# A vision tower's k parts issued by ScalarE, its sums multiplied at a step set for each batch, and fill products in the last group norm

## What was changed

The first batch's k parts: the three DMAs of the leading part of k's first half leave SyncE's queue and are issued by ScalarE, right behind the stage that makes it. NORMAL, the step of the sums' multiplication, becomes a list by batch, and MOVES shifts two of the three kinds of DMA ahead of it. In the last batch TensorE makes products that nobody reads ahead of GM, GV and WO0 (FILL), and the warming products ahead of the first row maximum go from 4 to 10. In the group norm the deviation is made in three operations where there were four, EPS is added elsewhere, and WO0 starts on the first half of z_high. Many steps in the tables move, and so do the lists of stages that VectorE and ScalarE take a step later.

```diff
-    "RV0": (17, 18, 18, 18), "RK1": 15, "A00": 25, "Y0": 28, "KV0": 23, "RV1": (18, 19, 21), "A02": 26, "A03": 26,
-    "A11": 30, "KV1": 23, "A12": 31, "A01": 25, "A10": 28, "Y1": 33, "WO0": (39, 40), "GM": 36, "A13": 31, "HU": 45,
+    "KT0": (20, 21), "RV0": (18, 18, 20), "KT1": 22, "RK1": (18, 18, 19), "Y0": 28, "KV0": 24, "A00": 25, "A02": 26,
+    "RV1": 21, "KV1": 24, "A03": 26, "A11": 29, "A12": 31, "A10": 28, "A01": 25, "Y1": (32, 33), "WO0": 40,
+    "GM": 36, "HU": (44, 45), "WO1": 41, "A13": 31, "H0": 49, "GV": 37, "U1": (46, 47, 48), "H1": 49, "Q0": 50,
...
+FILL = {"GM": 4, "GV": 3, "WO0": 10}
...
-OVER_LAG, NORMAL, MOVES = 7, 50, [0, 4, 9]
+OVER_LAG, NORMAL, MOVES = 7, [60, 52, 52, 54], [2, 5, 9]
...
-REP = [27, 2]
-V_COPY = [47, 0]
-V_COPY_FIRST = [-47, -38]
+REP = [29, 6]
+V_COPY = [47, 1]
+V_COPY_FIRST = [-40, -38]
...
-WARM, WARM_AGAIN = 9, 4
+WARM, WARM_AGAIN = 9, 10
...
-        if it >= 0 and t == NORMAL:
+        if 0 <= it < B and t == NORMAL[it]:
             out.append((t, "NM", it, WHOLE))
...
                 for i, part in (0, 0), (1, 0), (0, 1), (0, 2), (1, 1), (1, 2):
+                    if half == part == 0 and i:
+                        continue
...
-                    for a in range(2):
-                        at = slice((2 * i + a) * P, (2 * i + a + 1) * P)
-                        for k in range(KC):
-                            count = 2 * KC * n + KC * a + k
+                    for k in range(KC):
+                        for a in range(2):
+                            at = slice((2 * i + a) * P, (2 * i + a + 1) * P)
+                            count = 2 * KC * n + 2 * k + a
                             if mine(count, of):
                                 if n == len(pairs) - 1 and a == k == 0 and low_ready:
                                     low_ready()
+                                if n == a == 0 and k == 1 and second_ready:
+                                    second_ready()
...
+                if begin and b == B - 1:
+                    for _ in range(FILL.get(name, 0)):
+                        mm(o, split[:, 0, 0, 0, 0:P], split[:, 0, 0, 0, :], True, True)
...
-                        pe.wait_ge(z_high, KC * (b + 1))
-                    tokens_out(key, z, rwo, int(name[2]), mine, lambda: pe.wait_ge(z_done, KC * (b + 1)))
+                        pe.wait_ge(z_high, KC * b + 1)
+                    tokens_out(key, z, rwo, int(name[2]), mine, lambda: pe.wait_ge(z_done, KC * (b + 1)),
+                               lambda: pe.wait_ge(z_high, KC * (b + 1)))
...
+                    if name == "FK0" and b == 0:
+                        act.wait_ge(first_part, 2)
+                        for g in range(PARTS):
+                            if K_PART[g] == 0:
+                                act.dma_start(kr[g:KR:PARTS, 0:HH, :], split[:, 1, 0, 0, :]).then_inc(rep[0], 16)
...
+                    vlink(nc.vector.tensor_tensor(gvar[:, :], gmv[:, :, 0], bank(key)[:, 0:KC], ALU.subtract))
+                    for ft in range(KC):
+                        nc.vector.scalar_tensor_tensor(out=gd[:, ft:ft + 1], in0=gvar[:, ft:ft + 1], scalar=gvar[:, ft:ft + 1],
+                                                       in1=gmv[:, ft, 1:2], op0=ALU.mult, op1=ALU.add).then_inc(g_dev, 1)
                     inc_drained(nc.vector.tensor_scalar(gmu[:, :], bank(key)[:, 0:KC], -1.0, None, ALU.mult), key)
-                    wait_drained(dve, key)
-                    vlink(nc.vector.tensor_tensor(gvar[:, :], gmv[:, :, 0], gmu[:, :], ALU.add))
-                    vlink(nc.vector.tensor_tensor(gvar[:, :], gvar[:, :], gvar[:, :], ALU.mult))
-                    nc.vector.tensor_tensor(gd[:, :], gvar[:, :], gmv[:, :, 1], ALU.add).then_inc(g_dev, 1)
```

More of the change, by code:

```diff
@@ L86 @@
 AT_OPEN = {
-    "FQ0": 3, "FK0": 4, "FQ1": 5, "FK1": 7, "FV0": 8, "FV1": 16, "SQ0": 3, "SK0": 6, "SQ1": 15, "SK1": 16, "XS": 6,
+    "FQ0": 3, "FK0": 4, "FQ1": 5, "FK1": 10, "FV0": 14, "FV1": 15, "SQ0": 4, "SK0": 13, "SQ1": 28, "SK1": 34,
+    "XS": 5,
 }
 AT_FIRST = {
-    "FQ0": (-20, -19), "FK0": (-18, -16, -16), "FQ1": (-14, -13, -11), "FK1": (-10, -8), "FV0": (-7, -5, -4, -3),
-    "FV1": (-4, -3, -2, -1), "SQ0": -14, "SK0": -12, "SQ1": -3, "SK1": -3,
+    "FQ0": (-19, -18), "FK0": (-17, -16, -15), "FQ1": (-13, -12, -11), "FK1": (-10, -8), "FV0": (-7, -5, -4, -3),
+    "FV1": (-4, -3, -2, -1), "SQ0": -15, "SK0": -13, "SQ1": -8, "SK1": -2,
 }
@@ L94 @@
 END = [
[L95 to L103, removed]
+    (B - 1, "VT0/0/4 VT0/1/4"), (B - 2, "U1"), (B - 1, "VT0/2/4"), (B * NG - 1, "NR"), (B - 2, "H0"),
+    (B - 1, "VT0/3/4 VT1"), (B - 2, "H1"), (B - 1, "OP0 OP1/0/2 OP1/1/2 LA"), (B - 2, "H2 H3 Q0 Q1 H4 H5"),
@@ new lines @@
+    (B - 1, "HT0"), (B - 2, "Q2 Q3"), (B - 1, "HT1 RQ0 RK0 RK1/0/2 RK1/1/2 RV0 KT0 KT1 RV1 A00 A01 KV0"),
+    (B - 1, "KV1 SS A02 A03"), (B - 2, "Q4"), (B - 1, "RQ1 Y0 A10 A11 A12/0/2 A12/1/2"), (B - 2, "H6 Q5"),
+    (B - 1, "A13"), (B - 2, "H7"), (B - 1, "Y1"), (B - 2, "Q6"), (B - 1, "GM GV GZ WO0 WO1 LB"), (0, "CW"),
+    (B - 2, "Q7"), (0, "CS"), (B - 1, "HU0 HU1"), (B - 2, "V0/0/2 V0/1/2"), (0, "CN"), (B - 1, "U1"), (B - 2, "V1"),
+    (0, "CT"), (B - 1, "H0 H1 H2"), (0, "CU"), (B - 1, "H3 H4 H5 H6"), (0, "CH"),
@@ L104 @@
+    (B - 1, "H7 Q0 Q1 Q2 Q3 Q4 Q5 Q6 Q7"), (0, "CQ"), (B - 1, "V0 V1"), (0, "CV"),
 ]
 AT_LAST = {
[5 rows of a table removed]
-}
-VECTOR_BEHIND = ("A10", "FK0", "FQ1", "FV0", "H1", "H2", "H4", "H7", "HU0", "HU1", "KV1", "Q0", "Q1", "Q2", "Q3", "Q5", "RQ0", "RV0", "SK0", "SQ1", "SS", "WO0", "Y1")
-SCALAR_BEHIND = ("A02", "A10", "A12", "FK0", "KT0", "KV0", "LB", "OP0", "Q0", "Q4", "Q5", "Q6", "RQ0", "RQ1", "RV0", "SK0", "SQ0", "V1", "WO0", "WO1")
[4 rows of a table added]
+}
+VECTOR_BEHIND = ("A10", "FK0", "FQ1", "FV0", "H1", "H2", "H4", "H5", "H6", "HU0", "HU1", "KT1", "KV1", "Q0", "Q1", "Q2", "Q3", "Q5", "Q7", "RK0", "RQ0", "RV0", "SK1", "SQ0", "SQ1", "SS", "XS", "Y1")
@@ L116 @@
+SCALAR_BEHIND = ("A01", "A11", "A12", "FK0", "KT0", "KV0", "LB", "OP0", "Q0", "Q4", "Q5", "RK0", "RQ0", "RQ1", "RV0", "SK0", "SQ0", "V1", "WO0")
 VALUES_FIRST, VALUES_BEHIND = (), (2, 6, 10)
 PAIRS = ("VT", "HT", "HU")
+FILL = {"GM": 4, "GV": 3, "WO0": 10}
 CLS_START = {"C0": 28, "C1": 33, "C2": 36, "C3": 40, "C4": 44}
@@ L124 @@
 MOVED = NG // 2
-OVER_LAG, NORMAL, MOVES = 7, 50, [0, 4, 9]
+OVER_LAG, NORMAL, MOVES = 7, [60, 52, 52, 54], [2, 5, 9]
 MT_EARLY = 6
-REP = [27, 2]
-V_COPY = [47, 0]
-V_COPY_FIRST = [-47, -38]
+REP = [29, 6]
+V_COPY = [47, 1]
+V_COPY_FIRST = [-40, -38]
 REST_LOAD, CLASS_NORM = 5, 25
-W_SPLIT = [-62, -62, -57, 29, 34, 34, 35, 37, 38, 42]
-X_LOAD = 61
-WARM, WARM_AGAIN = 9, 4
+W_SPLIT = [-62, -62, -57, 29, 32, 32, 36, 39, 39, 42]
+X_LOAD = 59
+WARM, WARM_AGAIN = 9, 10
 Piece = namedtuple("Piece", "at of")
@@ L556, in product, with tokens_out @@
                 return last
-            def tokens_out(key, lhs, weights, i, mine, low_ready=None):
+            def tokens_out(key, lhs, weights, i, mine, low_ready=None, second_ready=None):
                 pairs = [(lhs[m], weights[n]) for m, n in ((0, 0), (0, 1), (1, 0))] if isinstance(lhs, list) else [(lhs, weights)]
@@ L752, in stage @@
                 elif name == "GV":
-                    pe.wait_ge(g_dev, b + 1)
+                    pe.wait_ge(g_dev, KC * (b + 1))
                     inc_full(mm(o[:, 0:KC], w("headmean"), gd[:, :], True, True), key)
@@ L1203, in stage @@
                     if b:
-                        dve.wait_ge(g_dev, b)
+                        dve.wait_ge(g_dev, KC * b)
                         dve.wait_ge(z_done, KC * b)
@@ L1214, in stage @@
                         last.then_inc(g_mean, 1)
+                        dve.wait_ge(g_mean, b + 1)
+                        vlink(nc.vector.tensor_scalar(gmv[:, :, 1], gmv[:, :, 1], EPS, None, ALU.add))
                     else:
@@ L1223, in stage @@
                         wait_full(dve, ("GV", b - 1))
+                    vlink(nc.vector.tensor_tensor(gvar[:, :], gmv[:, :, 0], bank(key)[:, 0:KC], ALU.subtract))
+                    for ft in range(KC):
+                        nc.vector.scalar_tensor_tensor(out=gd[:, ft:ft + 1], in0=gvar[:, ft:ft + 1], scalar=gvar[:, ft:ft + 1],
+                                                       in1=gmv[:, ft, 1:2], op0=ALU.mult, op1=ALU.add).then_inc(g_dev, 1)
                     inc_drained(nc.vector.tensor_scalar(gmu[:, :], bank(key)[:, 0:KC], -1.0, None, ALU.mult), key)
-                    wait_drained(dve, key)
-                    vlink(nc.vector.tensor_tensor(gvar[:, :], gmv[:, :, 0], gmu[:, :], ALU.add))
-                    vlink(nc.vector.tensor_tensor(gvar[:, :], gvar[:, :], gvar[:, :], ALU.mult))
-                    nc.vector.tensor_tensor(gd[:, :], gvar[:, :], gmv[:, :, 1], ALU.add).then_inc(g_dev, 1)
                 elif name == "GV":
                     wait_full(dve, key)
-                    dve.wait_ge(g_dev, b + 1)
```

(4 more changed lines are left out.)

## The computation

```python
logits = jnp.einsum('bhqd,bhkd->bhqk', q, k) / math.sqrt(HEAD_DIM)
vals = jnp.einsum('bhqk,bhkd->bhqd', jax.nn.softmax(logits, axis=-1), v)
h = vals.transpose(0, 2, 1, 3).reshape(B, S, D) @ w_out.T + b_out
h = concatenate([cls_tok, h], axis=1)
# retention: S = g * S + k v^T; y = q S; per head a mean and a variance over all tokens
out = (out - mean) * jax.lax.rsqrt(var + EPS)
h = h + (out.reshape(B, L, D) * gn_weight + gn_bias) @ Wo.T
h = h + (gelu(layernorm(h) @ U1 @ V1 + b1) @ U2) @ V2 + b2
```

## The kernel as it stood

| What | Value |
|---|---|
| time, median of 3 (lowest to highest) | 449.52 us (448.66 to 449.93) |
| the profiled execution's own time | 450.54 us |
| its span | 448.7 us |
| TensorE busy | 415.3 us (93%) |
| VectorE busy | 324.1 us (72%) |
| ScalarE busy | 250.8 us (56%) |
| GpSimd busy | 85.5 us (19%) |
| TensorE busy and granted clock, 34 to 134 us | 95.84 us, 0.98 |
| TensorE busy and granted clock, 410 to 420 us | 3.58 us, 0.82 |
| TensorE busy and granted clock, 420 to 430 us | 8.77 us, 0.84 |

### One profiled run, no edit

The page is one execution under the profiler, slowest core; times in us unless marked ns, Lnnn a source line. Parts: engine busy times, 40 slices in busy tenths (PEclk is TensorE's granted clock), DMA queues, the critical chain, the costliest instruction groups (busy, mean ns, idle before and its releaser), DMA issues. The chain is left out here.

```text
span 448.7 us, 7541 instructions
## 1 busy us (share of the span) xinstructions
PE 415.3 (93%) x2731; PEld 221.5 (49%) x2731; DVE 324.1 (72%) x684; ACT 250.8 (56%) x440; POOL 85.5 (19%) x88
## 2 busy tenths in 40 slices
PE   8899999899999988999999988998999898997697
PEld 3554233225665564325665464324575433585473
DVE  6788777789558996589558995589669844656662
ACT  4457768576663557676663557664363667412141
POOL 4472016114420012014420012011000011100120
PEclk9999989999999999999999999999999999999699
DMA  5727004233000502053000502042000020000011
GB/s 203 203 56 289 15 23 134 25 110 81 1 15 3 142 13 25 1 153 83 3 12 3 141 16 24 1 122 68 1 15 2 12 28 0 1 1 0 1 50 47
DMA packets 21821, 23.85 MB, mean 53 GB/s; under 512 B 5132, under 2 KB 19608, under 8 KB 21528
## 3 DMA queue, kind: packets, MB, share of 16 engines
q1 hardware_dynamic: 21784, 23.36, 18.9%
HBM read 6.31 MB, written 2.10 MB: 19 GB/s over the span
## 5 line engine op out<-in xcount | busy, mean ns | idle before, releaser
L1336 DVE TENSOR_REDUCE negmax<-mx_ps 128x1 f32<-128x512 f32 x256 | 165.7, 681 | 52.8 <-PE mx_ps L542 51.7
L1016 ACT ACTIVATE probs<-st_ps 128x512 f32<-128x512 f32 x256 | 146.2, 598 | 98.4 <-PE st_ps L542 96.8
L542 PE MATMUL mx_ps<-kr,qr 96*128 96x512 bf16 x256 | 99.4, 390 | 9.2 <-DVE negmax L1336 6.1
L542 PE MATMUL st_ps<-qr,kr 98*128 98x512 bf16 x256 | 97.5, 383 | 1.2 <-ACT probs L1016 0.7
L542 PEld LDWEIGHTS mx_ps<-kr,qr 96*128 96x128 bf16 x256 | 25.3, 99 | 98.8 <-DVE negmax L1336 71.3
L542 PE MATMUL pv_ps<-probs,vaug 128*32 128x512 f32 (+1 forms) x524 | 73.2, 603 | 0.0
L542 PEld LDWEIGHTS st_ps<-qr,kr 98*128 98x128 bf16 x256 | 25.0, 98 | 16.4 <-ACT probs L1016 8.4
L1424 POOL TENSOR_TENSOR grs<-gvar,mhalf 128x2 f32<-128x2 f32 x4 | 2.8, 690 | 119.4 <-DVE gvar L1232 119.4
L1393 POOL TENSOR_TENSOR vaug<-vstage,fpack 128x512 f32<-128x512 f32 x8 | 10.1, 1273 | 74.0 <-PE pv_ps L542 74.0
L542 PEld LDWEIGHTS pv_ps<-probs,vaug 128*32 128x32 f32 (+1 forms) x524 | 14.4, 110 | 17.9 <-issue 15.6
L1367 POOL TENSOR_TENSOR rstd<-rstd,mhalf 128x2 f32<-128x2 f32 x16 | 11.4, 710 | 53.9 <-DVE rstd L1072 53.9
(11 more groups left out here) (310 smaller groups left out, 708.9 us busy)
## 6 DMA issues: line engine op xcount, KB each, us to landing
qr<-split SPq DMA_DIRECT2D x48, 128.0 KB, 2.5
kr<-split SPq DMA_DIRECT2D x48, 128.0 KB, 2.4
hid<-weights SPq DMA_DIRECT2D x1, 1920.0 KB, 9.8
hn<-xt SPq DMA_DIRECT2D x3, 512.0 KB, 3.6
out_dram<-hn SPq DMA_DIRECT2D x6, 256.0 KB
rpack<-rest SPq DMA_DIRECT2D x1, 1223.0 KB, 5.8
moved<-oT SPq DMA_DIRECT2D x8, 128.0 KB, 2.6
sums<-rows SPq DMA_DIRECT2D x4, 256.0 KB
```

The costliest lines, as they stand in the source:

```text
L542: return nc.tensor.matmul(o, a, b, start=start, stop=stop, skip_group_check=check)
L1016: nc.scalar.activation(probs[:, kt % 2, j, :], st_ps[:, step % 2, :], ACT.Exp).then_inc(exp_done, 1)
L1336: nc.vector.tensor_reduce(negmax[:, n % 2, m % GS:m % GS + 1], mx_ps[:, m % 2, :], AX, ALU.max, negate=True).then_inc(max_done, 1)
```

## On the chip

Run time went down by 0.97%.

| | before | after |
|---|---|---|
| time, median (lowest to highest) | 448.72 us (447.84 to 449.93, 6 runs) | 444.78 us (444.21 to 445.23, 6 runs) |
| the profiled execution's own time | 450.54 us | 444.80 us |
| its span | 448.7 us | 443.0 us |

The ratio of the times is 0.9903, with a 95% interval of 0.9886 to 0.9921: the kernel is 1.0% faster. The six runs of before include the three that were known when the prediction was made. The two spans differ by 5.7 us and the medians by 3.9 us, because the profiled execution of before was slower than any of these six.

The account below looks back on a forecast made before the run. TensorE is busy some 95% from 34 to 400 us, so only its waits can be won there. Terms 2.5 + 1.5 + 1.5 + 0.3 - 1 = 4.8 us gave 444.7 us, range 441.5 to 449.0.

Parts of the forecast that it names:

- The sums' wait: VectorE's multiplication waits 5.8 us, twice, for the spreading DMA, delaying row maxima; later steps win 2.5 of TensorE's 5.3 us.
- WO0, the first half of the product with Wo, started on the first half of z_high: TensorE's 3.0 us wait behind ScalarE's z_high: starting WO0 on its first half wins 1.5 us.
- The fill products: Last batch's group norm: they hold up the clock, WO1 ends up to 2 us earlier, about 1.5 us left.
- Two links fewer ahead of GV: Group norm: a chain shorter by two links ahead of GV gives 0.3 us.
- The front: Before the first row-maximum product: moved issues bring it 1.9 us forward, ten warming products fill that gap; counted 0.
- The moved stages: Stages moved to other steps in the tables: counted at 1 us lost.
- The strongest way to the other side: Moved stages lose 6 us over four batches, fills overrun gaps at low clock: 451.5 us; chance of slower 0.10.

## Review

### Why the prediction was right in its total, and where its steps were not

The main cause is VectorE's wait in batch 0 for the DMA that spreads the softmax's sums. With that multiplication alone put back from step 60 to step 50, the changed kernel took 447.93 us instead of 444.78. These 3.15 us are two things: VectorE's wait of 2.4 us, behind which TensorE idled 1.85 us waiting for the row maxima, and a stretch at half the TensorE clock that came 1.7 us behind it and made products of 0.38 us take 0.63. One of its ten executions kept full clock and took 446.09 us, against 444.21 to 445.09 for the four of the changed kernel that did. The second cause is the clock elsewhere: with four warming products again instead of ten the changed kernel took 446.31 us, and its trace had stretches at half clock at 20 and 61 us that the ten products' trace does not have. The parts do not add: on the kernel before, the moved multiplication of batch 0 alone gave 447.30 us (448.48 before), ten warming products alone 448.64 us (no gain), and these two together with the fill products and the other three batches' later multiplication 444.88 us, all that the change gained. While the wait stood, it could cost the clock that the warming products had kept.

The mean granted clock of each execution says the same. The 36 executions of the kernel before beside the experiments took 450.1 us in the median at 0.985, 448.6 at 0.989 and 447.4 at 0.992; all six of the changed kernel stand at 0.995 or more. At an equal clock the number of warming products makes no difference: ten on the kernel before took 448.6 us at 0.988 or 0.989, and four in the changed kernel 445.0 and 445.1 at 0.996 and 0.995, where the changed kernel took 445.2 and 444.8. So what these products win shows in the clock alone. The moved multiplication does make one: 446.2 us at 0.988 or 0.989, on the kernel before.

The Trainium skill, in the page "PSUM — Partial Sum Buffer", section "Engine vs sequencer instructions", calls the queues of ScalarE, VectorE and GpSimd strict FIFO. This case agrees: the row maxima, whose products were ready, stood behind the one multiplication until the sums had landed, 2.36 us.

The prediction forecast 444.7 us, and 444.78 was measured. That it fits to 0.1 us is luck. It took 4.8 us from 449.52, the median of the three runs known then; over six runs before took 448.72, and the gain was 3.9 us. And its terms missed in opposite directions.

- The sums' wait, counted at 2.5 us: it held, at 2.14 us in the trace, and 3.15 us with the clock that came with it. But the prediction spread VectorE's 5.8 us over both waits. The other wait, 3.4 us in the last batch, cost nothing: in the kernel of before with ten warming products, the fills and all four multiplications moved, the lead over before, by the starts of the exponentials, is 3.36 us ahead of the place where that wait was taken away and 3.36 at the last exponential. Behind that it gained 1.3 us, of which 1.2 lie in the last group norm, where the fills are.
- WO0, the first half of the product with Wo, started on the first half of z_high, counted at 1.5 us: this gain does not show. The wait of 3.0 us did leave TensorE's list, but waits of 1.6 us for the normalised rows and 1.1 us for the maxima's DMA stand there now, and the kernel of before with the moved multiplication, the warming products and the fills alone kept the 3.0 us and still took 444.88 us. The step took a wait on TensorE's list for time that can be won. No run has this start without the moved stages, so what it is worth by itself in the middle is not shown.
- The fill products, counted at 1.5 us: the mechanism held in the trace and the size did not. From the first z_high of the last batch to VectorE's addition behind WO1, the second half of the product with Wo, it was 6.58 us before (417.50 to 424.08) and is 5.51 us now (412.47 to 417.98), 1.07 us less. With the fills and the old order of WO0 it was 5.50 us (412.43 to 417.93), with the early start of WO0 and no fills 5.99 us (411.86 to 417.85). So the prediction added two terms that win much the same time here: without the fills the median rose by 0.2 us only, within the spread of the runs. Of the fours of products before, read as 1.05 us each but the last, the first took 1.20 and the fifth 0.85.
- Two links fewer ahead of GV, the variance, counted at 0.3 us: from ScalarE's copy of the last retention output (Y1) to the power on GpSimd it took 3.87 us before and takes 3.59 now, 0.28 less. But with the old chain and the fills it took 3.74 us, and with the new chain and no fills 3.72, so each has about half of it.
- The front, counted at 0: this step failed too. The first row-maximum product did start when the ten warming products ended, at 18.10 us against 18.30, as forecast. But the prediction took these products for lost time that eats the second queue's gain. With ten of them the clock stayed at full and the first exponential came at 35.3 us instead of 36.9; with four it came at 36.2 us, although the first product was ready at 17.47 us. The queue was not needed: on the kernel before, ten warming products alone brought the first exponential to 35.2 us. The half-clock stretch at 61 us (1.26 us) was not seen at all, though the page's clock line has a slice below the others there.
- The moved stages, counted at 1 us lost: with WO0's start they were to gain 0.5 us in the middle. Between step 56 and the last exponential the changed kernel lost 0.26 us against before, and the kernel without both, which has the moved multiplications, the warming products and the fills, lost 0.08 and took 444.88 us (ratio to before 0.9916, interval 0.9889 to 0.9943). Together they are worth nothing that shows; one by one they were not measured.

The strongest way to the other side, moved stages that break the order and fills that overrun at the low clock, did not come about: the fills ended at 413.20 us, when z_high's first half was just ready, and WO0's first product started at 413.34.

The Trainium skill's page "TensorE: Matmul & The Clock Gate", in the section "Part 1: The HAM clock gate (the 'warmup' mystery)", says that the throttled clock is the default and that activity releases it, with 1.2 and 2.4 GHz as the two levels. The traces agree on two levels, granted clocks of 0.50 and 1.00, with products of 0.63 us at the one and 0.38 at the other, and on idling ahead of the falls near 20, 86 and 412 us (0.50 to 0.95, 1.85 and 2.41 us of it). The fall near 61 us fits it less: the 0.75 us of idling ahead of it stand in the traces without that fall too.

What stays open: why the three traces with four warming products all have a stretch at half clock between 59.0 and 64.8 us, some 40 us behind those products, and the five with ten have none there, though TensorE's work and waits just ahead are the same. The profiled execution of before, 450.54 us at 0.985, is one of those with the lowest clock, so the 5.7 us between the two spans hold more half clock than the 3.9 us between the medians; where the other executions lost theirs, no rows show.

### What to carry to other kernels

A multiplication that needs a DMA's data should stand behind the time at which the data lands, not behind the step at which it is first wanted: on an engine that works in order, what stands behind it is the price (2.4 us of wait here, 3.15 us of time). Where TensorE has a gap of a few us, products that nobody reads can be cheaper than the gap, since the clock behind it decides what the next products take. Parts that keep the clock have to be tried together with the waits that lose it: alone, the warming products showed no gain at all.

### What was not expected of the hardware

The same idling does not always cost the clock. TensorE's wait of 1.82 to 1.85 us at the sums is in three traces: in the kernel before full clock followed it (products of 0.38 us), in two others half clock 1.7 and 1.8 us later (0.63 us). The wait ahead of the first row-maximum product was 0.95 us before and 0.50 us in the changed kernel with four products, both followed by half clock at 20 us, and 1.07 us in the kernel with only the multiplication moved, which kept full clock there. The executions spread accordingly: 3.7 us over ten runs in that kernel, 1.0 us over six in the changed one.
